# Self-attention on one core: orders written out for the first, the middle and the last pass, inputs projected chunk by chunk, and a scaling by a spread product

## The edit

1. The lists. `BEFORE` goes; `FIRST_PASS` is a list of its own for pass 0 and what it does ahead for pass 1, `USUAL` is another order of the same steps for passes 1 to 6 (the loop makes six rounds and not seven), `LAST_PASS` is a list for pass 7.
2. The loads. SP issues the four chunks of x and the four of the first weights one after the other without a wait: chunks 2 and 3 of the weights go to `early_w`, which lies in the place of `pr` (not written before `hi_p.0`). `acc` is loaded after the first pass's output weights.
3. The opening. `open_up` makes the first two tiles (`proj.0.4`, `proj.0.0`) together, chunk by chunk: for each chunk six matmuls, as soon as its parts are split.
4. The scaling. POOL multiplies by a tensor_tensor whose second operand is the reciprocal spread along the row, where it used a tensor_scalar; a semaphore increment ahead of it goes.
5. `p` has four buffers; `exp.h` waits for `tp` of four heads before.

The wait on `full` ahead of `split_wo` stands as it was; `full.at(0, 0)` is 6 before and after.

```diff
+FIRST_PASS = {
+    "pe": """
+        proj.0.4 proj.0.0 proj.0.5 proj.0.1 proj.0.2 proj.0.3 vtr.0 s.0 proj.1.4 s.1 s.2 tp.0 proj.1.0 s.3 tp.1
+        proj.1.1 s.4 tp.2 proj.1.2 pv.0 s.5 tp.3 proj.1.5 s.6 tp.4 pv.1 s.7 tp.5 proj.1.3 s.8 tp.6 pv.2 wo.0.0
+        s.9 tp.7 wo.0.1 pv.3 s.10 vtr.1 tp.8 s.11 wo.1.0 tp.9 wo.1.1 s.12 tp.10 pv.4 proj.0.4+ s.13 tp.11
+        proj.0.0+ tp.12 s.14 proj.0.1+ tp.13 pv.5 s.15 proj.0.2+ tp.14 wo.2.0 pv.6 s.0+ tp.15 proj.0.5+
+        proj.0.3+ s.1+ pv.7 wo.2.1 s.2+ tp.0+ wo.3.0 tp.1+ vtr.0+ s.3+ wo.3.1""",
+    "act": """
+        split_x.0 split_w.0 split_x.1 split_w.1 split_x.2 split_w.2 split_x.3 split_w.3 split_x.4 split_x.5
+        split_x.6 swap.0.4 swap.0.0 split_x.7 vt.0 hi_qk.0.4 swap.0.1 split_wo.0 split_wo.1 hi_qk.0.0 swap.0.2
+        hi_qk.0.1 swap.0.3 vhi.0 split_wo.2 split_wo.3 exp.0 hi_qk.0.2 swap.1.4 hi_qk.0.3 exp.1 hi_p.0 exp.2
+        hi_qk.1.4 swap.1.0 hi_p.1 exp.3 swap.1.1 hi_p.2 hi_qk.1.0 exp.4 swap.1.2 hi_qk.1.1 hi_y.0 hi_p.3 exp.5
+        vt.1 hi_qk.1.2 hi_p.4 exp.6 hi_y.1 hi_p.5 exp.7 swap.1.3 hi_p.6 split_w.0+ split_w.1+ exp.8 hi_y.2
...
+    "dve": """
+        low_x.0 low_w.0 low_x.1 low_w.1 low_x.2 low_w.2 low_x.3 low_w.3 low_x.4 low_x.5 low_x.6 consts cos.0.4
+        cos.0.0 rsum.0.4 low_x.7 rsum.0.0 cos.0.1 rsum.0.1 cos.0.2 vlo.0 tops.0 rsum.0.2 cos.0.3 rec.0 rsum.0.3
+        tops.1 rec.1 cos.1.4 tops.2 rsum.1.4 lo_p.0 rec.2 tops.3 cos.1.0 lo_p.1 rec.3 rsum.1.0 tops.4 cos.1.1
...
+    "pool": """
+        consts turn.0.4 turn.0.0 low_qk.0.4 turn.0.1 low_wo.0 low_wo.1 low_qk.0.0 turn.0.2 low_qk.0.1 turn.0.3
+        low_wo.2 low_wo.3 scale.0 low_qk.0.2 turn.1.4 low_qk.0.3 scale.1 scale.2 low_qk.1.4 turn.1.0 scale.3
+        turn.1.1 low_qk.1.0 scale.4 turn.1.2 low_qk.1.1 scale.5 low_qk.1.2 scale.6 scale.7 turn.1.3 low_w.0+
+        low_w.1+ scale.8 low_qk.1.3 scale.9 low_w.2+ low_w.3+ scale.10 scale.11 scale.12 turn.0.4+ scale.13
...
+}
 USUAL = {
     "pe": """
+        pv.0 tp.2 s.4 proj.1.4 tp.3 proj.1.0 s.5 proj.1.1 proj.1.2 s.6 tp.4 proj.1.5 s.7 tp.5 pv.1 s.8 proj.1.3
+        s.9 tp.6 wo.0.0 tp.7 pv.2 wo.0.1 tp.8 s.10 pv.3 vtr.1 tp.9 s.11 wo.1.0 s.12 tp.10 wo.1.1 pv.4 s.13 tp.11
+        proj.0.4+ tp.12 proj.0.0+ s.14 pv.5 proj.0.1+ tp.13 wo.2.0 s.15 pv.6 tp.14 proj.0.2+ s.0+ proj.0.5+
+        tp.15 s.1+ proj.0.3+ tp.0+ pv.7 wo.2.1 tp.1+ s.2+ wo.3.0 vtr.0+ s.3+ wo.3.1""",
     "act": """
...
+        swap.1.3 hi_p.6 split_w.0+ split_w.1+ exp.9 hi_p.7 hi_y.2 hi_qk.1.3 hi_p.8 split_w.2+ hi_y.3 vhi.1
+        exp.10 split_w.3+ hi_p.9 exp.11 hi_p.10 exp.12 hi_y.4 hi_p.11 exp.13 swap.0.4+ hi_p.12 swap.0.0+
...
     "dve": """
...
+        rsum.1.1 rec.6 cos.1.2 tops.7 rsum.1.2 lo_p.5 tops.8 rec.7 lo_y.1 rec.8 tops.9 cos.1.3 lo_p.6 add.0.0
+        rsum.1.3 rec.9 lo_p.7 lo_y.2 add.0.1 lo_p.8 tops.10 lo_y.3 vlo.1 tops.11 rec.10 lo_p.9 add.1.0 tops.12
+        rec.11 lo_p.10 rec.12 add.1.1 tops.13 lo_y.4 lo_p.11 rec.13 cos.0.4+ lo_p.12 rsum.0.4+ tops.14 cos.0.0+
...
     "pool": """
+        low_qk.0.1 turn.0.2 scale.0 low_qk.0.2 scale.1 turn.0.3 low_qk.0.3 scale.2 scale.3 low_wo.0 low_wo.1
+        scale.4 turn.1.4 low_wo.2 low_wo.3 turn.1.0 low_qk.1.4 scale.5 turn.1.1 low_qk.1.0 turn.1.2 scale.6
+        low_qk.1.1 scale.7 low_qk.1.2 scale.8 turn.1.3 low_w.0+ low_w.1+ scale.9 low_qk.1.3 low_w.2+ scale.10
+        low_w.3+ scale.11 scale.12 scale.13 turn.0.4+ turn.0.0+ low_qk.0.4+ scale.14 low_qk.0.0+ turn.0.1+
         scale.15""",
 }
+LAST_PASS = {
     "pe": """
...
+        s.8 wo.0.0 tp.7 pv.2 s.9 wo.0.1 tp.8 s.10 pv.3 vtr.1 s.11 tp.9 wo.1.0 s.12 pv.4 tp.10 s.13 wo.1.1 tp.11
+        s.14 tp.12 pv.5 s.15 tp.13 pv.6 tp.14 wo.2.0 tp.15 pv.7 wo.2.1 wo.3.0 wo.3.1""",
     "act": """
...
+        hi_p.10 exp.13 hi_p.11 hi_p.12 exp.14 hi_y.5 hi_p.13 exp.15 hi_y.6 hi_p.14 hi_p.15 hi_y.7""",
     "dve": """
...
+        tops.12 lo_y.4 tops.13 rec.12 lo_p.10 add.1.1 rec.13 lo_p.11 tops.14 lo_p.12 tops.15 rec.14 lo_y.5
+        lo_p.13 rec.15 lo_y.6 lo_p.14 add.2.0 lo_p.15 lo_y.7 add.2.1 add.3.0 add.3.1""",
+}
...
-        p = sb("a_p", [P, 3, 3 * P])
+        p = sb("a_p", [P, 4, 3 * P])
+        pr_mem = nc.sbuf_base
         pr = sb("a_pr", [P, 2, 2, 2, 3 * P], F32R)
+        early_w = nc.alloc_sbuf_tensor_at("a_early_w", [P, 2, FEAT_A], F32, offset=pr_mem)
         y_mem = nc.sbuf_base
...
-            part(BEFORE, 0, start=-FIRST)
-            with e.Fori(0, KVH - 1) as g:
+                    handle(step, g0, ahead, place.get(((READS.get(kind, kind), *numbers), ahead)),
+                           orders is FIRST_PASS and not ahead)
+
+            part(FIRST_PASS, 0, start=-FIRST)
+            with e.Fori(1, KVH - 1) as g:
                 part(USUAL, g)
-            part(USUAL, KVH - 1, last=True)
...
+            for j in range(C):
+                load_x(j)
+                dst, done = (raw[:, j, :], raw_in[j]) if j < 2 else (early_w[:, j - 2, :], early_in[j - 2])
+                sp.dma_start(dst, w_qkv[0, :, j, :]).then_inc(done.sem, 16)
+            for dst, src in ((cos, cos_t), (sin, sin_t), (idf, eye), (msk, mask)):
+                sp.dma_start(dst[:], src).then_inc(consts_in.sem, 16)
+            for i in range(C, NHALF * C):
+                load_x(i)
             for g in range(KVH):
-                for j in range(RAW):
-                    if g == 0 and j < C:
-                        load_x(j)
-                    if j >= 2 or g:
+                for j in range(0 if g else C, RAW):
+                    if g == 0 and j < C + 2:
+                        sp.wait_ge(w_lo.sem, w_lo.at(g, j - C + 1))
+                    else:
                         s, k = (w_lo, j - 1) if 2 <= j < C + 2 else (wo_lo, j - C - 1 if j > C else j - 1)
                         sp.wait_ge(s.sem, s.at(g, k))
                     src, n = (w_qkv[g, :, j, :], FEAT_A) if j < C else (w_o[g, :, j - C, :], D)
                     sp.dma_start(raw[:, j % 2, 0:n], src).then_inc(raw_in[j % 2].sem, 16)
-                    if g == 0 and j == C - 1:
-                        for dst, src in ((cos, cos_t), (sin, sin_t), (idf, eye), (msk, mask)):
-                            sp.dma_start(dst[:], src).then_inc(consts_in.sem, 16)
-                        for i in range(C, NHALF * C):
-                            load_x(i)
-                        sp.dma_start(acc[:], x_rows).then_inc(acc_in.sem, 16)
+                if g == 0:
+                    sp.dma_start(acc[:], x_rows).then_inc(acc_in.sem, 16)
...
+            def open_up(k):
+                for c in range(C):
+                    pe.wait_ge(w_hi.sem, w_hi.at(0, c + 1))
+                    pe.wait_ge(w_lo.sem, w_lo.at(0, c + 1))
+                    pe.wait_ge(x_hi.sem, c + 1)
+                    pe.wait_ge(x_lo.sem, c + 1)
+                    for i, (_, n, t) in enumerate(OPENING):
+                        for s, (a, m) in enumerate(PARTS):
+                            mm = pe.matmul(bank_of(k + i)[:], w[:, a, c, t * HD:(t + 1) * HD],
+                                           xt[:, m, c, n * HALF:(n + 1) * HALF], start=c == 0 and s == 0,
+                                           stop=c == C - 1 and s == 2)
+                        if c == C - 1:
+                            mm.then_inc(full.sem, 1)
...
-                    act.wait_ge(t_made.sem, t_made.at(g, h - 2))
+                    act.wait_ge(t_made.sem, t_made.at(g, h - 3))
...
-                    pool.sem_inc(held.sem, 1)
                     for qt in range(2):
-                        seen = p[:, h % 3, seen_by(qt)]
-                        pool.tensor_scalar(seen, seen, rec[:, h, qt:qt + 1], None, ALU.mult).then_inc(scaled.sem, 1)
+                        seen = p[:, h % 4, seen_by(qt)]
+                        pool.tensor_tensor(seen, seen, rec[:, h, qt:qt + 1].to_broadcast([P, (qt + 1) * P]), ALU.mult)\
+                            .then_inc(scaled.sem, 1)
```

More of the change, by code:

```diff
@@ L100 @@
[L100 to L103, removed]
-    "dve": """
[L105 to L111, removed]
+        exp.3 split_wo.0 split_wo.1 hi_y.0 hi_p.2 exp.4 swap.1.4 hi_p.3 split_wo.2 split_wo.3 swap.1.0 hi_qk.1.4
@@ L127 @@
+        hi_p.6 exp.8 hi_p.7 hi_qk.1.3 hi_y.2 exp.9 hi_p.8 hi_y.3 vhi.1 exp.10 hi_p.9 exp.11 hi_y.4 exp.12
+        hi_p.10 exp.13 hi_p.11 hi_p.12 exp.14 hi_y.5 hi_p.13 exp.15 hi_y.6 hi_p.14 hi_p.15 hi_y.7""",
     "dve": """
-        low_w.0 low_w.1 low_x.0 low_x.1 low_x.2 low_w.2 low_x.3 low_w.3 low_x.4 low_x.5 low_x.6 low_x.7 consts
-        acc cos.0.4 rsum.0.4 cos.0.0 rsum.0.0 cos.0.1 rsum.0.1 tops.0 rec.0 tops.1 cos.0.2 rsum.0.2 rec.1
-        cos.0.3 rsum.0.3 tops.2 lo_p.0 rec.2 tops.3 vlo.0 lo_p.1 rec.3""",
+        tops.4 lo_y.0 lo_p.2 rec.4 tops.5 cos.1.4 rsum.1.4 rec.5 cos.1.0 lo_p.3 tops.6 rsum.1.0 cos.1.1 rec.6
@@ L131 @@
+        rsum.1.1 lo_p.4 tops.7 cos.1.2 lo_y.1 rsum.1.2 rec.7 lo_p.5 tops.8 cos.1.3 lo_p.6 rsum.1.3 rec.8 add.0.0
+        lo_p.7 tops.9 lo_y.2 rec.9 add.0.1 lo_p.8 tops.10 lo_y.3 tops.11 vlo.1 rec.10 lo_p.9 rec.11 add.1.0
```

(23 more changed lines are left out.)

113 lines of the change are left out of this document (61 added, 52 removed).

## The computation

```python
qkv = hidden_states @ w_qkv                  # 32 query heads, 8 key and value heads, width 128
q, k = _apply_rope(q, k, cos, sin)
att = jnp.einsum('bkgtd,bksd->bkgts', qg, k) * SCALING
att = jnp.where(causal, att, -jnp.inf)
att = jax.nn.softmax(att, axis=-1)
y = jnp.einsum('bkgts,bksd->bkgtd', att, v)
return y @ w_o                               # heads joined to rows of 4096 before it
```

## Where the time went without the edit

| | us |
|---|---|
| median of 3 runs (1999.56 to 2001.71) | 1999.63 |
| the profiled execution | 2003.77 |
| its span, first to last instruction | 2001.5 |
| PE busy (95% of the span) | 1896.2 |
| DVE busy (61%) | 1222.8 |
| ACT busy (59%) | 1185.3 |
| POOL busy (36%) | 723.9 |

### One profiled run, no edit

One profiled execution on the slowest core, in us unless ns is written; L12 is line 12 of the kernel. 1 busy time (PEld: TensorE's weight loads), 2 busy tenths in 40 slices (PEclk: granted clock), 3 DMA queues, 4 the chain that ended last, 5 costly groups with the idle time before them and its releaser, 6 DMA issues. The chain is left out here.

```text
span 2001.5 us, 28253 instructions
## 1 busy us (share of the span) xinstructions
PE 1896.2 (95%) x9512; PEld 1543.7 (77%) x9512; DVE 1222.8 (61%) x2131; ACT 1185.3 (59%) x2071; POOL 723.9 (36%) x674
## 2 busy tenths in 40 slices
PE   5899999999999969999999999999999999999798
PEld 3787878878787848987778977779777798777576
DVE  3455555555555560367785578865687746788554
ACT  4556666566665633457776467775577764777621
POOL 2768777687876632310111201104011131011331
PEclk8899999999999979999999999999999999999999
DMA  3101001010010123310001200102001114000220
...
DMA packets 55586, 85.57 MB, mean 43 GB/s; under 512 B 7237, under 2 KB 40389, under 8 KB 54599
## 3 DMA queue, kind: packets, MB, share of 16 engines
q1 hardware_dynamic: 55496, 84.38, 13.5%
...
## 5 line engine op out<-in xcount | busy, mean ns | idle before, releaser
L1074 PE MATMUL b_o_ps<-b_pr,b_v 128*97 128x512 f32 (+1 forms) x1440 | 376.8, 395 | 11.5 <-DVE b_pr L928 10.0
L1061 PE MATMUL b_s<-b_q,b_kt 97*128 97x512 f32 (+1 forms) x1440 | 374.9, 394 | 2.1 <-DVE b_v L1173 2.1
L1180 DVE TENSOR_REDUCE b_mx<-b_m 128x1 f32<-128x1024 f32 (+1 forms) x256 | 286.7, 1120 | 120.9 <-PE b_m L1032 119.3
L928 DVE TENSOR_TENSOR b_pr<-b_pf,b_pr 128x1024 fp32r<-128x1024 f32 (+1 forms) x256 | 310.7, 1213 | 67.6 <-ACT b_pr L922 67.6
L1131 ACT ACTIVATE b_pf<-b_s 128x1024 f32<-128x1024 f32 (+1 forms) x256 | 247.4, 967 | 135.7 <-PE b_s L1061 135.7
L1074 PEld LDWEIGHTS b_o_ps<-b_pr,b_v 128*97 128x97 f32 (+1 forms) x1440 | 232.0, 163 | 111.8 <-ACT b_pr L922 11.9
L1223 POOL TENSOR_TENSOR b_y<-b_recs,b_o 96x512 f32<-96x512 f32 x32 | 42.0, 1311 | 755.1 <-ACT b_recs L1146 755.1
L1061 PEld LDWEIGHTS b_s<-b_q,b_kt 97*128 97x128 f32 (+1 forms) x1440 | 262.8, 185 | 64.9 <-issue 3.7
L319 PE MATMUL a_ring<-a_xt,w_a 128*128 128x512 f32 x1152 | 288.4, 402 | 10.8 <-DVE a_xt L482 9.6
L922 ACT ACTIVATE b_pr<-b_pf 128x1024 fp32r<-128x1024 f32 (+1 forms) x256 | 257.6, 1006 | 42.1 <-PE b_o_ps L1074 38.3
L319 PEld LDWEIGHTS a_ring<-a_xt,w_a 128*128 128x128 f32 x1152 | 216.8, 194 | 55.2 <-issue 12.1
(11 more groups left out here) (113 smaller groups left out, 2606.2 us busy)
## 6 DMA issues: line engine op xcount, KB each, us to landing
...
```

Of the source, the lines that this page charges most:

```text
L928: dve.tensor_tensor(pr[0:rows, k % 2, LO, 0:n], pf[0:rows, k % 2, 0:n], f(pr[0:rows, k % 2, HI, 0:n]), ALU.subtract).then_inc(p_lo.sem, 1)
L1061: mm = pe.matmul(ps_s[k % 2][0:rows, i * BANK:(i + 1) * BANK], kt[:, a, kv, t0:t0 + rows], q[:, kv % 2, m, hp * BANK:(hp + 1) * BANK], sta ...
L1074: mm = pe.matmul(ps_o[0:HD2 + 1, :], v[0:rows, a, t, g // 2, :], pr[0:rows, k % 2, m, i * BANK:(i + 1) * BANK], start=t == 0 and s == 0, s ...
L1180: dve.reduce_max(mx[:, g % 2, t, half:half + 1], ps_m[:, 0:MAXW[half][1]], X).then_inc(mx_made.sem, 1)
```

## On the chip

The kernel now needs 2.5% less time.

The changed kernel takes 1951.94 us (median; 1948.49 to 1955.19), the one before beside it 2000.67: a ratio of 0.9753 (0.9730 to 0.9776), 48.7 us less where 38.3 were forecast. The profiled executions are 2003.77 and 1950.31 us, 53.5 apart.

| us | before | predicted | after |
|---|---|---|---|
| first matmul | 9.60 | 7.25 | 7.00 |
| `s.0` / `s.2` | 29.69 / 47.69 | 31.5 / 40.5 | 30.18 / 39.42 |
| start of the second pass | 148.88 | 124.5 | 120.36 |
| a middle pass | 83.99 | 82.0 | 81.09 |
| last pass | 67.7 | 65.7 | 65.26 |

The account below looks back on a forecast made before the run. PE bounds a middle pass, with 2.25 us lost; the opening loses more. Opening -24.4, middle passes -11.8, last pass -2.1 sum to -38.3 us: 1965.5 profiled, median 1961; forecast's own range 1952 to 1970, whole range 1950 to 1984.

Parts of the forecast that it names:

- the three places named: PE's idle time in self-attention: opening -24.4 us, six middle passes -11.8 us, last pass -2.1 us.
- rival 4: Opening: the ramp's gaps vanish, clock rises at once and ACT's stall is shorter; 7 us less, 1954; chance 0.04.
- Start: Opening: PE starts at about 7.25, 13 matmuls at the lower clock, 11 at full, both tiles ready at 15.7.
- `s.0` and `s.2`: First scores in the opening: starts at 31.5 and 40.5, with PE waiting ahead of each.
- ACT's stall: Opening: ACT waits ahead of `split_wo` for six finished projections, until 26.9, some 4 us.
- the walk along POOL's queue: Opening: from 27.6, nine POOL steps of 1.29 and `scale.0` (1.3) lie ahead of `s.2`, 12.9 us.
- The 3 us for the lower clock: Opening: matmuls at the lower clock after the two gaps move the second pass from 121.4 to 124.5.
- The middle pass: Passes 1 to 6: 83.97 to 82.0 us each, with 0.25 left for a late `wo.1.0`; six passes -11.8 us.
- The scaling: POOL's pair of scalings: 1.50 to 1.3 us, saving POOL 3 us a pass, moving only the queue ahead of `tp`.
- Rivals 2 and 3: Dearer scaling on POOL: 2.0 us a pair gives 1991, chance 0.12; 2.4 a pair gives 2011, chance 0.04.
- The fourth buffer: Middle order: the fourth buffer of `p` costs nothing, it only loosens `exp`.
- The last list: Last pass: waits at `tp.12` 0.4, `pv.6` 1.9, `pv.7` 1.1, 3.4 us against 5.57; -2.1 us.

Follow-up runs that it names:

- the better list: Changed kernel with output-weight splits moved behind the rotation on ACT and POOL in the first list, and DVE's last list reordered; 1944.98 us, ratio 0.9726.

## Review

### Why the prediction was right, and where its sizes were off

- **Mechanism and sign** held: PE's idle time in self-attention, in the three places named. The size was off by 10.1 us in self-attention, all one way: 4.1 in the opening, 5.6 in the middle passes, 0.4 in the last. So the median lies at the lower edge of the forecast's own 1952 to 1970, and some of the 48.7 us can be the 4.5 of `between`. None of the rivals came about; the time is near rival 4's, but the gaps ahead of `s.0` and `s.2` that were to vanish there are still 6.7 us.
- **Start.** PE starts at 7.00 for 7.25, and the third projection at 14.56 for 15.7: only 10 matmuls ran at the slow pace, not 13. That is luck of this execution: with the same start it was 8 without ACT's wait, 12 with the old scaling and 13 with the better list.
- **`s.0` and `s.2`.** 30.18 and 39.42 for 31.5 and 40.5. ACT's stall is 4.29 us. From the first split (25.71) the walk along POOL's queue gives 13.6 us to `s.2`, and 13.7 were measured. (By the prediction's own prices `s.1` would be done by 35.8, not 36.6; `s.2` waits for POOL beyond either.)
- **The 3 us for the lower clock** were the term that was wrong in the opening. It did fall in the first gap, but stood low from 28.4 to 35.2, where `s.2` waited for POOL anyway. Without that cost, and with `s.2` 1.1 us earlier, the second pass came 4.1 us sooner. From `s.2` on 80.94 us were measured and 80.9 worked out.
- **The middle pass** was mis-sized by 0.9 us: 2.90 saved and not 1.97. I had counted PE's idle time (2.25) and left 0.25 of it; no wait is left, and a wait costs more than its idle time. The three waits of pass 1 of the kernel before, with what stands around them:

```profile
177.90 2.94 PE L369 MATMUL a_ring<-a_wo,a_y 128*128 128x512 f32 x12
181.75 0.54 PE L344 MATMUL a_t<-idf,a_p 128*128 128x128 f32 x3 [0.91 <-POOL a_p L576]
182.04 1.31 PE L355 MATMUL a_y_ps<-a_pr,a_v 128*128 128x512 f32 x6
183.19 0.85 PE L336 MATMUL a_s<-a_qk 128*128 128x128 f32 x6
184.48 0.54 PE L344 MATMUL a_t<-idf,a_p 128*128 128x128 f32 x3 [0.44 <-POOL a_p L576]
184.96 0.96 PE L336 MATMUL a_s<-a_qk 128*128 128x128 f32 x6
185.75 2.94 PE L369 MATMUL a_ring<-a_wo,a_y 128*128 128x512 f32 x12
189.59 0.54 PE L344 MATMUL a_t<-idf,a_p 128*128 128x128 f32 x3 [0.90 <-POOL a_p L576]
```

  Against the same steps in a pass of after:

```profile
144.41 0.49 PE L412 MATMUL a_t<-idf,a_p 128*128 128x128 f32 x3
144.66 3.02 PE L437 MATMUL a_ring<-a_wo,a_y 128*128 128x512 f32 x12
147.52 0.49 PE L412 MATMUL a_t<-idf,a_p 128*128 128x128 f32 x3
147.77 1.30 PE L423 MATMUL a_y_ps<-a_pr,a_v 128*128 128x512 f32 x6
```

  From the start of an output to that of `tp` are 2.86 us in the stream and 3.85 behind the wait, from `tp` to the next step 0.25 and 0.29: 1.03 for an idle time of 0.91. The second wait (1.29 where an `s` takes 0.69, then 0.48 for 0.25) costs 0.83 for 0.44, the third 1.03 for 0.90. Together that is 2.89, the whole gain of a pass: the overlap with the step ahead, and some with the step behind, is lost at each wait. That the old scaling in the new list gave the forecast's 82.0 is chance: its wait is behind `rsum.1.3`, not ahead of `wo.1.0`.
- **The scaling** was forecast at 1.3 a pair, from plain products; it is 1.07 by the means of its two instructions (0.616 + 0.449), and 0.97 as the pair runs (the median, for 1.50 before). The rule from the Trainium skill's GPSIMD Engine Reference (Engine selection), by which the two-input form is the dearer one, does not hold for this operand: it is 0.32 us cheaper on 256 columns. Rivals 2 and 3 fell with it. "That alone moves nothing but the queue" was too little: alone it is worth 1.62 us a pass.
- **The fourth buffer**: in these lists three would ask for one more wait, not only a tighter one; the price is nothing in a middle pass, as said, but for another reason than "it only loosens".
- **The last list**: waits of 0.58, 1.77 and 1.22 for 0.4, 1.9 and 1.1, and 2.5 us saved for 2.1 (5.57 less 3.4 is 2.2).

Open is what sets the places where the clock falls in the opening, to which 2 to 4 us of the differences between these runs belong.
